# Swin block on Trainium2: values, projection and mixing on 64x64 tiles of the array, key masks moved from VectorE to ScalarE

## The chip, the cores and the metric

The kernel runs on the 8 cores of one Trainium2 chip. Every core does one eighth of the work, with the same program and no exchange with the others. The metric is the device time of the slowest core, in microseconds, as the median of several runs. A profile is taken of one execution; its page describes the slowest core of that execution.

## What is computed

The input x has the shape (4, 128, 128, 48), in 32-bit floats. The reference is one Swin transformer block with windows of 8x8 tokens, 3 heads of 16 channels and a hidden width of 192:

```
h    = layernorm(x) split into windows of 64 tokens
q,k,v = h @ qkv_w + qkv_b                      (48 -> 3 x 48, 3 heads of 16)
attn = softmax(q @ k.T * 16**-0.5 + bias[head]) (64 x 64 per window and head)
x    = x + (attn @ v) @ proj_w + proj_b
out  = x + gelu(layernorm(x) @ fc1_w + fc1_b) @ fc2_w + fc2_b
```

There are 1024 windows, 128 on each core. The mixing of a head is attn @ v; its softmax is divided out afterwards, by a sum that comes out of the same matmul through a column of ones beside v.

## The kernel before

A core works through 4 batches (BATCHES) of two stripes. A batch has 32 windows. These are held as 8 units of four windows: index a is the half of the partitions on the token side, b the other half of a token pair. Two units (e = 0, 1) with their four windows each make a "pair", p; there are 4 pairs in a batch and 16 in all. Each engine has its own instruction stream, written out by hand in an order that interleaves the stages of neighbouring pairs. Semaphores tie the streams together. Nothing is planned by a tool, so the order in the source is the order on each engine.

For one pair the stages are these. TensorE makes the scores on four 64x64 tiles (`scores`, L524). VectorE adds the position bias and takes the row maxima (`top`, L1043, L1048). GpSimd subtracts them (`lower`, L449). ScalarE takes the exponential (`exp`, L812). TensorE turns the probabilities (`turn_probs`, L538, two banks, e = 0 and 1), ScalarE copies them to SBUF (`probs_t_out`, L780, one copy for each e), and TensorE mixes (`mix`, L554). VectorE divides by the sums (`normalise`, L1056, L1062).

Around a batch TensorE also makes Q and K (`project_qk`, L501, 64x64 tiles), V (`project_v`, L510), turns tokens and heads (L489, L561) and projects the heads (`project_heads`, L569). ScalarE copies the results out: `qk_out` (L786), `v_out` (L804), `heads_out` (L834), `tokens_out` (L774). So that one score matmul serves three heads, the keys are spread into k_blocks, once for each head, with the channels of other heads set to zero. In the kernel before, VectorE does this for heads 0 and 1 in one instruction (`mask_k`, L1032) and ScalarE for head 2 (`last_head_k`, L791).

V, mixing and projection contract over all 128 partitions, with outputs on 64: two tiles of 128 rows by 64 columns. This works because v_blocks (L963) and wproj hold zeros where the two windows of a pair of tokens would mix; half of every product is zero. Mixing has its own bank of PSUM, mixed_ps, and V, the projection and the last turn of heads share another, single_ps. An f32 matmul is issued as two instructions, so counts in the profile are twice those in the source; transposes are one each.

The MLP uses the halves of a batch as 8 rounds, r. TensorE turns the normalised tokens (`turn_tokens2`, L577). ScalarE copies them out, three times (`tokens2_out`, L818, L822), VectorE takes the low parts (`tokens2_rest`, L1072), TensorE runs three chunks of fc1 (L587, L593), ScalarE the gelu (L841) and TensorE fc2 (L602), and VectorE adds the result to x (L1114). The MLP of round 0 starts inside the last attention batch. Between the two phases stands a piece of code of its own. In it the projection of the last batch (two calls), the statistics of its rows, fc2 of round 0 and fc1 of round 1 are written out in an order of their own, with the turn of round 2 as its last step.

At the start TensorE runs matmuls on zeros (`keep_warm`, L611, 512 columns each): two ahead of the weights and one behind their first use (L617).

## Time and profile before

| | |
|---|---|
| median of 3 runs | 127.88 us (127.08 to 127.96) |
| the profiled execution on the device | 127.47 us |
| its span on the slowest core, core 0 | 125.6 us (other cores from 123.1) |
| TensorE busy | 108.9 us, 87% |
| VectorE busy | 91.8 us, 73% |
| ScalarE busy | 86.8 us, 69% |
| GpSimd busy | 73.9 us, 59% |
| mask on VectorE (L1032) | 16 instructions, 678 ns each |
| mask on ScalarE (L791) | 16 instructions, 509 ns each |
| V copy (L804) | 16 instructions, 485 ns each |

Times in the rows are microseconds from the start of the span unless marked ns. PE is TensorE's matmuls, PEld its weight loads, DVE VectorE, ACT ScalarE, POOL GpSimd, SP the queue that issues the transfers. PEclk is the clock that TensorE was granted, as a share of full speed. It has two levels here, 1.2 and 2.4 GHz, so a mean of 0.75 is half a stretch at each.

### The profile page before, as it was taken

What the parts mean: (1) busy time and instruction counts of PE and PEld (TensorE: products, weight loads), DVE (VectorE), ACT (ScalarE), POOL (GpSimd) and SP (SyncE); (2) the same over time, 40 slices, a digit from 0 to 9 for tenths busy, and PEclk for the clock granted to TensorE, in tenths of its full rate; (3) what the DMA queues carried; (4) which work ended last, traced back from release to release, by engine and by line L of the source; (5) the groups of instructions that cost most, each with busy time, mean ns of one, the idle gap of its engine ahead of it and who ended that gap; (6) DMA issues with size and microseconds to landing.
All of it is one profiled execution on the core that took longest, in us unless ns stands there. A gap on an engine that the chain in (4) does not pass through costs nothing.

```text
span 125.6 us, 4154 instructions; the slowest of 8 cores (123.1 to 125.6 us)
## 1 busy us (share of the span) xinstructions
PE 108.9 (87%) x1682; PEld 85.9 (68%) x1682; DVE 91.8 (73%) x264; ACT 86.8 (69%) x169; POOL 73.9 (59%) x142
## 2 busy tenths in 40 slices
PE   5747797996999998999989999786973999999990
PEld 2116665873789877888877878675953788888790
DVE  5776276999879996899969799993894428566611
ACT  4023737698689989589895899789464837887710
POOL 7082718766884488655895675889998991000000
PEclk9985559999999999999999999999999599999998
DMA  4999800000000000000000000000001010121113
GB/s 96 182 291 332 317 23 0 0 5 0 0 8 0 3 5 5 0 0 5 3 0 5 5 0 0 5 0 0 5 0 63 0 36 32 63 68 63 36 35 125
DMA packets 3346, 5.70 MB, mean 45 GB/s; under 512 B 256, under 2 KB 2688, under 8 KB 3200
## 3 DMA queue, kind: packets, MB, share of 16 engines
q1 hardware_dynamic: 3328, 5.45, 14.6%
q8 instruction: 13, 0.21, 0.7%
q14 instruction: 5, 0.04, 0.1%
HBM read 3.88 MB, written 1.57 MB: 43 GB/s over the span
## 4 chain that ended last, share of the span: by engine, by line
PE 67%; ACT 11%; DVE 9%; POOL 6%; DMA 3%; issue 2%; SPq 0%; DVEq 0%; POOLq 0%; ACTq 0%
PE probs_t_ps L602 12%; PE scores_ps L524 10%; PE mixed_ps L554 8%; PE probs_t_ps L538 6%; PE single_ps L510 5%; PE pair_ps L501 4%; PE pair_ps L489 4%; PE scores_ps L593 4%; POOL lowered L449 4%; DMA x_in<-x_front 3%; PE scores_ps L587 3%; PE pair_ps L561 3%; ACT qk_t L786 2%; PE pair_ps L577 2%; PE single_ps L569 2%
## 5 line engine op out<-in xcount | busy, mean ns | idle before, releaser
L449 POOL TENSOR_TENSOR lowered<-biased,row_top 128x768 f32<-128x768 f32 x16 | 23.6, 1474 | 18.6 <-DVE row_top L1048 18.6
L1043 DVE TENSOR_TENSOR biased<-scores_ps,other_weights 128x768 f32<-128x768 f32 x16 | 15.3, 955 | 3.9 <-PE scores_ps L524 3.8
L780 ACT ACTIVATE probs_t<-probs_t_ps 128x384 f32<-128x384 f32 x32 | 13.9, 486 | 4.5 <-PE probs_t_ps L538 4.2
L812 ACT ACTIVATE probs<-lowered 128x768 f32<-128x768 f32 x16 | 13.5, 846 | 4.8 <-POOL lowered L449 4.8
L1072 DVE TENSOR_TENSOR tokens_both<-pair_ps,tokens_both 64x512 fp32r<-64x512 f32 x16 | 11.0, 689 | 7.2 <-ACT tokens_both L822 7.1
L554 PE MATMUL mixed_ps<-v_blocks,probs_t 128*64 128x34 f32 x384 | 13.7, 222 | 2.8 <-ACT probs_t L780 2.8
L602 PEld LDWEIGHTS probs_t_ps<-other_weights,hidden 128*64 128x64 f32 x384 | 14.1, 144 | 2.6 <-issue 2.6
L1048 DVE TENSOR_REDUCE row_top<-biased 128x12 f32<-128x768 f32 x16 | 15.3, 953 | 0.6
L554 PEld LDWEIGHTS mixed_ps<-v_blocks,probs_t 128*64 128x64 f32 x384 | 13.0, 138 | 3.8 <-issue 3.2
L524 PE MATMUL scores_ps<-k_blocks,qk_t 64*64 64x192 f32 x256 | 14.8, 348 | 0.6 <-DVE k_blocks L1032 0.6
L602 PE MATMUL probs_t_ps<-other_weights,hidden 128*64 128x48 f32 (+1 forms) x384 | 14.9, 238 | 0.0
L538 PE MATMUL probs_t_ps<-first_weights,probs 128*128 128x128 f32 x96 | 13.7, 278 | 1.2 <-ACT probs L812 1.2
L538 PEld LDWEIGHTS probs_t_ps<-first_weights,probs 128*128 128x128 f32 x96 | 10.5, 141 | 4.6 <-ACT probs L812 3.8
L1032 DVE TENSOR_TENSOR k_blocks<-qk_t,scores_ps 128x512 f32<-128x512 f32 x16 | 10.8, 678 | 2.5 <-ACT qk_t L869 2.5
L331 POOL TENSOR_TENSOR normed<-centred,rstd 128x384 f32<-128x384 f32 x14 | 11.5, 831 | 0.4
L524 PEld LDWEIGHTS scores_ps<-k_blocks,qk_t 64*64 64x64 f32 x256 | 8.5, 137 | 2.2 <-DVE k_blocks L1032 1.0
L1114 DVE TENSOR_TENSOR x<-probs_t_ps,x 128x384 f32<-128x384 f32 x8 | 4.4, 556 | 7.3 <-PE probs_t_ps L602 7.3
L786 ACT ACTIVATE qk_t<-pair_ps 128x1024 f32<-128x1024 f32 x7 | 7.2, 1028 | 3.8 <-PE pair_ps L501 3.8
L822 ACT ACTIVATE tokens_both<-pair_ps 64x512 fp32r<-64x512 f32 x16 | 9.4, 588 | 0.2
L501 PE MATMUL pair_ps<-tokens_t,wqkv 64*64 64x256 f32 (+1 forms) x128 | 9.3, 415 | 0.0
L841 ACT ACTIVATE hidden<-scores_ps 128x512 f32<-128x512 f32 x16 | 8.7, 601 | 0.2
L818 ACT ACTIVATE tokens_high<-pair_ps 128x512 fp32r<-128x512 f32 x8 | 4.8, 604 | 5.6 <-PE pair_ps L577 5.6
(102 smaller groups left out, 217.8 us busy)
## 6 DMA issues: line engine op xcount, KB each, us to landing
x<-x_back SPq DMA_DIRECT2D x1, 1536.0 KB, 12.6
out<-x SPq DMA_DIRECT2D x8, 192.0 KB, 2.0
x_in<-x_front SPq DMA_DIRECT2D x3, 384.0 KB, 8.1
other_weights<-other SPq DMA_DIRECT2D x1, 472.0 KB, 7.8
x_in<-x_front SPq DMA_DIRECT2D x2, 192.0 KB, 3.2
first_weights<-first SPq DMA_DIRECT2D x1, 241.5 KB, 4.3
```

The source lines that it names most:

```text
L331: return eng.tensor_tensor(target[:, :, js, :], window_tokens(source[:, :, :])[:, :, js, :], broadcast(windows(roots[:, :])[:, :, js], 3, ...
L449: pool.tensor_tensor(lowered[:, p % 2, :, :], biased[:, p % 2, :, :], broadcast(row_top[:, p % 2, :], 2, TOK), ALU.subtract).then_inc(lowe ...
L501: mm = pe.matmul(qk_of(bank)[PAD * a:PAD * a + PAD, b, m, columns], wqkv[rows, PAD * m:PAD * m + PAD], tokens_t[rows, quads, TOK * a:TOK * ...
L524: mm = pe.matmul(scores_ps[TOK * b:TOK * b + TOK, a, at:at + HEADS * TOK], qk_t[rows, part, 0, pair, b, TOK * e:TOK * e + TOK], k_blocks[r ...
L538: mm = pe.transpose(probs_t_ps[:, e, 128 * h:128 * h + 128], probs[:, p % 2, e, h, :, :].rearrange("p a t -> p (a t)"), ident)
L554: mm = pe.matmul(mixed_ps[rows, at:at + MIX], probs_t[:, e, h, rows], v_blocks[:, part, 2 * pair + e, h, b, :], start=True, stop=True)
L602: mm = pe.matmul(fc2_ps[half][rows, C2 * m + own.start:C2 * m + own.stop], hidden[:, half, chunk, 128 * m + rows.start:128 * m + rows.stop ...
L780: act.activation(turned_probs_out(e), turned_probs(e), ACT.Copy).then_inc(probs_t_ok, 1)
L812: act.activation(probs[:, p % 2, :, :, :, :].rearrange("p e h a t -> p a (e h) t"), lowered[:, p % 2, :, :].rearrange("p (a eh) t -> p a e ...
L1043: dve.tensor_tensor(biased[:, p % 2, :, :].rearrange("p (ae h) t -> p ae (h t)", h=HEADS), scores_ps[:, :, 0:2 * HEADS * TOK].rearrange("p ...
L1048: dve.tensor_reduce(row_top[:, p % 2, :], biased[:, p % 2, :, :], AX.X, ALU.max).then_inc(max_ok, 1)
L1072: return dve.tensor_tensor(tokens2_both[other, half, a, :], turn2_ps[own, :], tokens2_both[own, half, a, :].bitcast(F32), ALU.subtract)
```

## The change

V, projection and mixing contract over 64 partitions in place of 128, so each of them makes twice as many matmuls, of half the columns, on four tiles of 64x64. V is now held by token rows (v_rows) without zero blocks and the weights for it shrink. Mixing writes into free columns of the two banks of the turned probabilities, so the turn of a pair waits for the heads of the pair before, and mixing waits for both copies of its probabilities. V and the projection share both banks of shared_ps. ScalarE copies V in one instruction.

ScalarE masks the keys of heads 1 and 2, VectorE those of head 0. At the start, 6, 4 and 4 short matmuls on zeros (128 columns) stand ahead of the turn of tokens, ahead of the first Q and K projection and behind it. Between attention and MLP the turn of round 2 and its copies move ahead of the last projection and of fc1 of round 1, and the two last sums of the projection become one.

```diff
-MIX = 2 * HD + 2
+MIX = HD + 1
-QKV = 2 * PAD + C2
+QKV = 2 * PAD + C
-        mixed_ps, single_ps = ps("mixed_ps"), ps("single_ps")
+        shared_ps = ps2("shared_ps")
+        mixed_ps = probs_t_ps[:, :, HEADS * 128:HEADS * 128 + 2 * HEADS * MIX]
+        single_ps = shared_ps[:, 0, :]
...
+        SHORT_TOKENS, SHORT_TURNED, SHORT_PROJECTED = 6, 4, 4
...
-            pool.memset(heads_t[C2:C2 + 1, :, :], 1.0).then_inc(ones_made, 1)
-            pool.wait_ge(ones_made, 1)
+            pool.memset(heads[:, :, :, :, :], 0.0).then_inc(heads_zeroed, 1)
+            pool.wait_ge(heads_zeroed, 1)
+            pool.memset(heads[:, :, :, :, C:C + 1], 1.0).then_inc(ones_made, 1)
...
             def project_v(part):
                 for u in range(UNITS):
-                    for a in range(2):
-                        rows = slice(TOK * a, TOK * a + TOK)
-                        mm = pe.matmul(single_ps[rows, C2 * u:C2 * u + C2], tokens_t[:, UNITS * part + u, rows],
-                                       wqkv[:, 2 * PAD:QKV], start=True, stop=True)
+                    for b in range(2):
+                        for a in range(2):
+                            rows, tokens = slice(PAD * b, PAD * b + PAD), slice(TOK * a, TOK * a + TOK)
+                            mm = pe.matmul(shared_ps[tokens, b, C * u:C * u + C],
+                                           tokens_t[rows, UNITS * part + u, tokens], wqkv[rows, 2 * PAD:QKV],
+                                           start=True, stop=True)
...
             def turn_probs(p):
 
+                wait(pe, heads_ok, p)
                 wait(pe, probs_ok, p + 1)
...
-                wait(pe, heads_ok, p)
+                wait(pe, probs_t_ok, 2 * p + 2)
                 for e in range(2):
-
-                    wait(pe, probs_t_ok, 2 * p + e + 1)
                     for h in range(HEADS):
                         at = MIX * (HEADS * e + h)
-                        for b in range(2):
-                            rows = slice(TOK * b, TOK * b + TOK)
-                            mm = pe.matmul(mixed_ps[rows, at:at + MIX], probs_t[:, e, h, rows],
-                                           v_blocks[:, part, 2 * pair + e, h, b, :], start=True, stop=True)
+                        for a in range(2):
+                            for b in range(2):
+                                rows, queries = slice(TOK * a, TOK * a + TOK), slice(TOK * b, TOK * b + TOK)
+                                mm = pe.matmul(mixed_ps[queries, a, at:at + MIX], probs_t[rows, e, h, queries],
+                                               v_rows[rows, part, b, 2 * pair + e, h, :], start=True, stop=True)
...
+            def keep_warm_short(matmuls):
+                for _ in range(matmuls):
+                    pe.matmul(single_ps[:, 0:128], warm_zeros[:, 0:128], warm_zeros[:, 0:128], start=True, stop=True)
...
             keep_warm(WARM_AFTER)
+            keep_warm_short(SHORT_TOKENS)
             pe.wait_ge(first_pads, 1)
...
                 turn_tokens(half)
+            keep_warm_short(SHORT_TURNED)
...
             project_qk(pair_ps, 0, 2, 2).then_inc(qk_mm, 1)
+            keep_warm_short(SHORT_PROJECTED)
...
-            wait(pe, heads_t_ok, 2 * BATCHES)
-            project_heads(mixed_ps, 0)
-            project_heads(single_ps, 1)
-
             wait(pe, tokens2_t_ok, 2)
             wait(pe, tokens2_block_ok, 2)
+            wait(pe, normed2_ok, 3)
+            turn_tokens2(2)
+
+            wait(pe, heads_t_ok, 2 * BATCHES)
+            project_heads(0)
+            project_heads(1, HALF * C)
+
             for chunk in range(CHUNKS):
                 fc1_chunk(1, 1, chunk)
-
-            wait(pe, normed2_ok, 3)
-            turn_tokens2(2)
...
-            def last_head_k(part, pair):
-                act.activation(k_blocks[:, part % 2, pair, :, :, HEADS - 1, :].rearrange("p b e t -> p (b e) t"),
-                               qk_t[:, part % 2, 1, pair, :, :].rearrange("p b (e t) -> p (b e) t", e=2),
-                               ACT.Copy, scale=k_mask[:, HEADS - 1:HEADS]).then_inc(last_k_ok, 1)
+            def last_heads_k(part, pair):
+                for h in range(1, HEADS):
+                    ins = act.activation(k_blocks[:, part % 2, pair, :, :, h, :].rearrange("p b e t -> p (b e) t"),
+                                         qk_t[:, part % 2, 1, pair, :, :].rearrange("p b (e t) -> p (b e) t", e=2),
+                                         ACT.Copy, scale=k_mask[:, h:h + 1])
+                ins.then_inc(last_k_ok, 1)
...
             heads_out(single_ps, 2 * BATCHES - 1)
+            wait(act, turned2, 3)
+            tokens2_out(0)
             for chunk in range(CHUNKS):
                 gelu(1, 1, chunk)
-            wait(act, turned2, 3)
-            tokens2_out(0)
...
+            def add_last_proj():
+                tokens = x2_batch(BATCHES - 1).rearrange("p a j c -> p a (j c)")
+                dve.wait_ge(proj_mm, 2 * BATCHES)
+                dve.tensor_tensor(tokens, shared_ps[:, :, 0:WIN * C], tokens, ALU.add).then_inc(x2_ok, 2)
...
             add_bias(0)
-            add_proj(BATCHES - 1, mixed_ps, 0)
+            tokens2_rest(2, 0)
+            add_last_proj()
             late_stats(BATCHES - 1, 0)
-            add_proj(BATCHES - 1, single_ps, 1)
             late_stats(BATCHES - 1, 1).then_inc(stats_ok, 1)
...
             add_mlp(0, 0)
-            tokens2_rest(2, 0)
```

## Rows read from the trace of the kernel before

**Rows 1.** The list of cores: span and mean granted clock.

```profile
core 0: 125.6 us, clock 0.942
core 1: 124.1 us, clock 0.959
...
core 7: 124.2 us, clock 0.982
```

**Rows 2.** Stretches of core 0: length, busy time (instructions) by engine, PEclk, DMA.

```profile
9.38:14.72 5.34, 3.92 (x40) 3.15 (x40) 2.77 (x18) 2.53 (x5) 2.73 (x11) 0.50 1.03 344
14.72:20.85 6.13, 5.35 (x65) 3.46 (x65) 3.22 (x4) 3.01 (x7) 2.77 (x6) 0.66 0.13 48
...
49.10:65.86 16.76, 16.21 (x299) 13.33 (x296) 14.69 (x38) 14.05 (x29) 11.63 (x20) 1.00 0.01 2
93.55:96.20 2.65, 0.00 (x2) 0.00 (x1) 2.14 (x6) 1.76 (x4) 2.42 (x7) 1.00 0.22 74
96.20:101.73 5.53, 5.53 (x60) 4.50 (x61) 1.38 (x2) 3.24 (x6) 5.20 (x8) 0.69 0.01 3
101.73:105.66 3.93, 3.93 (x61) 3.31 (x61) 2.71 (x4) 3.25 (x6) 2.20 (x3) 1.00 0.16 50
```

**Rows 3.** The same view of core 2, its first stretches.

```profile
8.91:13.40 4.49, 2.60 (x42) 2.15 (x41) 2.77 (x18) 2.43 (x5) 1.88 (x10) 1.00 1.03 352
13.40:18.84 5.44, 3.43 (x64) 2.33 (x64) 3.39 (x4) 3.00 (x7) 3.60 (x7) 1.00 0.36 138
18.84:23.10 4.26, 4.25 (x71) 3.45 (x71) 3.98 (x14) 2.99 (x7) 3.18 (x4) 1.00 0.00 0
```

**Rows 4.** The same view of core 5, the stretch that answers to core 2's third.

```profile
18.47:24.07 5.60, 5.60 (x70) 4.93 (x71) 3.89 (x14) 3.92 (x8) 3.19 (x4) 0.70 0.00 0
```

**Rows 5.** The timeline of TensorE on core 0 in the second batch: start, length, instructions.

```profile
50.78 0.88 PE L538 MATMUL probs_t_ps<-first_weights,probs 128*128 128x128 f32 x6
51.58 0.88 PE L510 MATMUL single_ps<-wqkv,tokens_t 128*64 128x96 f32 x16
52.29 0.84 PE L554 MATMUL mixed_ps<-v_blocks,probs_t 128*64 128x34 f32 x24
53.07 0.88 PE L524 MATMUL scores_ps<-k_blocks,qk_t 64*64 64x192 f32 x16
...
57.88 1.19 PE L489 MATMUL pair_ps<-first_weights,normed 128*128 128x128 f32 x8
```

**Rows 6.** Timeline: TensorE's matmuls from 53.06 to 53.10, its weight loads from 53.06 to 53.15.

```profile
53.07 0.39 PE L524 MATMUL scores_ps<-k_blocks,qk_t 64*64 64x192 f32 x4
...
53.06 0.21 PEld L524 LDWEIGHTS scores_ps<-k_blocks,qk_t 64*64 64x64 f32 x8
```

**Rows 7.** The chain that ended last, in order of time: start, length, what.

```profile
62.95 1.03 ACT qk_t L786
...
65.04 0.89 PE mixed_ps L554 x24
...
88.23 1.73 PE probs_t_ps L602 x48
```

**Rows 8.** The timeline of ScalarE on core 0, second batch and begin of the MLP.

```profile
51.36 0.87 ACT L780 ACTIVATE probs_t<-probs_t_ps 128x384 f32<-128x384 f32 x2 [1.36 <-PE probs_t_ps L538]
...
56.65 1.07 ACT L834 ACTIVATE heads_t<-pair_ps 96x512 f32<-96x512 f32 x2
...
60.20 0.51 ACT L791 ACTIVATE k_blocks<-qk_t,first_weights 128x256 f32<-128x256 f32 x1
60.60 1.08 ACT L774 ACTIVATE tokens_t<-pair_ps 128x512 f32<-128x512 f32 x2
...
93.65 0.60 ACT L818 ACTIVATE tokens_high<-pair_ps 128x512 fp32r<-128x512 f32 x1
```

**Rows 9.** Core 7: a stretch by engine, and the last keep_warm in TensorE's timeline.

```profile
91.00:101.00 10.00, 7.35 (x72) 5.84 (x71) 5.02 (x15) 6.09 (x13) 9.36 (x17) 0.83 0.07 21
...
7.61 1.91 PE L611 MATMUL single_ps<-warm_zeros 128*128 128x512 f32 x2
```

121 lines of the change are left out of this document (56 added, 65 removed).

## The prediction, made before the changed kernel was run

> **What bounds the kernel now.** On the page I read the busy shares and the 40 slices first: TensorE is the busiest engine, ScalarE and VectorE come next, and the granted clock falls to half speed early and once more late. The list of cores comes next [rows 1]. The slowest, core 0, has the lowest mean clock, so the time is partly a matter of which core gets the most low stretches. The stretches by engine [rows 2, 3] separate the two things: a full batch takes 16.76 us at full clock with 16.21 us of TensorE, while core 0 ran its first two stretches at 0.50 and 0.66 and core 2 did the same work at 1.00 in 0.85 and 0.69 us less. Then the order of TensorE's blocks in a batch [rows 5], nearly gapless but for one place: the mixing of the third pair. The chain of waits [rows 7] leaves TensorE there for ScalarE, from qk_t at 62.95 to mixing at 65.04. ScalarE's own order [rows 8] shows why it is the second engine of the loop: its instructions stand close together, and TensorE's turn of tokens at 57.88 starts right behind its heads_t (56.65 + 1.07), the Q and K projection behind its tokens_t (60.60 + 1.08).
>
> **The sum is made against the profiled execution**: 127.47 us on the device, 125.6 us of span on core 0, so 1.87 us around the span. The median of the runs is 127.88, 0.4 above it.
>
> **Tiles: V, projection, mixing.** Mixing was 24 instructions on two tiles, 12 deep in each, 0.78 us from its start to the start of the scores behind it [rows 5]; it becomes 48 on four tiles of half the rows and half the columns, again 12 deep in each. Four tiles of 64x64 do start together: four score matmuls lie in the 40 ns after 53.06, and eight weight loads in 90 ns [rows 6]. With 34 columns or fewer the depth sets the time, at 0.065 us a step, so I take 0.70 us: 0.78 less a change of tile shape ahead of the scores, which now run on the same tiles. Bounds: 0.55 (columns halve it partly) and 1.56 (time goes with the number of instructions, rival B). V and the projection are 8 deep before and after, 96 columns becoming 48: from 0.71 to 8 x 0.065 = 0.52 us. That gain does not arrive. Mixing now starts only after both copies of probs_t, as its output lies in both banks of probs_t_ps. The turn of the probabilities starts at 50.78, ScalarE's two copies run 51.36 to 52.23 [rows 5, 8], so mixing can start at 52.36 where it started at 52.29. A quarter of a batch thus goes from 1.51 + 0.78 to 1.58 + 0.70 us: nothing. The turn of the probabilities now waits for the heads of the pair before. VectorE makes these within 0.7 us of a mixing and a whole block of scores stands between, so that wait costs 0 (bound 0.1); behind it on TensorE stand V and mixing.
>
> **ScalarE.** Per batch four calls of last_heads_k make two activations in place of one: 0.51 us each, 0.40 from start to start (60.20 to 60.60 [rows 8]). Two v_out make one activation of 128x384 (0.49) in place of two. Net +0.6 us a batch, but what counts is where. The v_out savings lie just before a wait for turned probabilities and are lost in it. The added masks lie in three chains:
> - before heads_out, whose end starts the turn of tokens (57.72, then 57.88 [rows 5, 8]): +0.40, less 0.12 as v_out no longer delays probs_t, +0.25 taken;
> - before tokens_out, whose end starts the Q and K projection (61.68): +0.40;
> - between qk_out and the copies of probs_t, inside the stall: +0.40 for the mask and +0.38 for the second copy, less what mixing saves behind it, +0.60 taken. Mixing started 2.09 us after qk_out and took 0.89 [rows 7]; it will start 2.85 after it and take 0.70, so 3.55 against 2.98.
> The head of a batch gains 0.14, once, where scores follow mixing without a change of tile shape; more the exp behind it does not let through. So a batch [rows 2] grows by 0.25 + 0.40 + 0.60 - 0.14 = 1.1 us. Two batches (n = 1 and 2) do this; the first has no heads_out and a shorter quarter and gets +0.85; its opening, where two ScalarE masks (0.40 + 0.51) replace one VectorE mask of 0.68 (page) on the way to the first scores, +0.2. Together +3.25. VectorE's mask falls to about 0.38 (bounds 0.3 and 0.68) sixteen times; VectorE waits for TensorE in the loop, so this saving is worth 0 (bound -0.3 a batch).
>
> **The last batch and the begin of the MLP.** In the last batch heads_out, tokens2_out and the mask push the turns of pairs 13 and 14 by 0.4 to 0.5, but its first fc1 waits for VectorE's tokens2, which hardly moves: +0.25. Behind it the last mixing waits for both copies, +0.15: +0.4, less 0.14 at the head of the batch. Then comes the reordering. TensorE idles 2.65 us from 93.55 to 96.20 [rows 2]: it waits for VectorE's tokens2 of round 2, which ScalarE fed only from 93.65 [rows 8], behind three gelu. With the turn ahead of the projection it is issued at about 90.4 (88.23 + 1.73 for fc2 [rows 7], 0.4 late); ScalarE's copies and VectorE's halves end 3.15 us later, as they did (96.20 less a turn at 93.05), and by then fc1 of round 1 is done too: the idle time falls from 2.65 to about 0.1, and two projections give 0.25. The three gelu that ScalarE now runs behind the copies come as their fc1 does, at no cost (bound 0.5). VectorE pays: add_last_proj, the statistics and the first MLP sum, some 3.3 us, now stand between these halves and the next, which end 0.6 after TensorE wants them. Net -2.55 - 0.25 + 0.6 + 0.4 = -1.8 us. The first store on SP's queue leaves 3 us later; only the end waits for it. The statistics are 1.2 us later for GpSimd, which has over 1 us of slack before TensorE needs the last norm; 0 (bound 0.5). All parts without the clock: 3.25 - 0.14 - 1.8 = **+1.3 us** on every core.
>
> **The clock.** Late: 5.53 us at 0.69 for what takes 3.93 at 1.00 [rows 2], 1.6 us on core 0, and core 7 shows the same late drop [rows 9]; with the idle time gone, so is this. Front: cores that are warm when the weights come (0, 1, 4, 5, 6) gain from the short matmuls, core 0 up to 1.5 us [rows 2, 3]. But core 7, and two more like it, are cold when they come: the last keep_warm takes 1.91 us on core 7, to 9.5, so that the first turn, ready by then, stands right behind it [rows 9]. There twelve instructions of a quarter of these columns come on top: all cold 12 x 0.24 = 2.9, all warm half of that; I take 1.7, near the warm end, since keep_warm itself should raise the clock soon behind it, less 0.1 for a weight transfer that is 10% smaller. The other two groups of short matmuls, 16 x 0.12 = 1.9 us, lie in the waits for tokens_t and k_blocks, 1.9 us on core 2 [rows 3] and longer by the second mask: 0.1. VectorE's and GpSimd's memsets of the front change by under 0.3 us net of what goes and lie in waits for data: 0 (bound 0.3). The shorter V also lengthens the idle time ahead of the first turned probabilities. After 2.0 us of it in 5.44 core 2 kept its clock, and core 5, in the same place, went low: 4.26 against 5.60 us for the next stretch [rows 3, 4]; bounds 0 and 1.34, I take 0.4, as it must hit the slowest core to count.
> So core 0: 125.6 + 1.3 - 1.5 - 1.6 + 0.4 = 124.2, core 7: 124.2 + 1.3 - 1.6 + 1.7 + 0.4 = 126.0. Slowest 126.0, on the device **127.9 us**; 128.0 with the 0.1 of the other groups.
>
> **Rivals.**
> A, faster: the front stays warm everywhere and nothing is held up by the short matmuls. Then core 1, with little to gain early, is last: 124.1 + 1.3 - 1.0 = 124.4, 126.3 on the device; if masks too are half hidden, 125. For it: five of eight cores were warm in time. Against: core 7 and its like.
> B, slower: time goes with the number of instructions. Mixing would take 48 x 0.0325 = 1.56 us, V 32 x 0.044 = 1.42 (from 0.71 for 16 [rows 5]); 16 x 0.78 + 16 x 0.71 = +24 us, 152; where only mixing does so and by half, +6, 134. Against it: the four starts in 40 ns [rows 6]. The Trainium skill, page "TensorEngine Tiling (Array Packing)", section Performance Considerations, speaks against this change: each matmul has about 60 cycles of overhead, and one should not take a tiling factor from a dimension that is already small. By that rule, with its cycles at the full clock of 2.4 GHz and no overlap of tiles, an estimate for mixing would be 48 x 25 ns = 1.2 us, and for the whole 128.0 + 16 x 0.5 = 136.
> C, slower: ScalarE's stall lowers the clock inside the loop. TensorE would idle 0.4 us before the Q and K projection and 1.6 us before mixing, in 4 us. It decides where one low stretch falls into the loop of the core that is last: 1.3 to 1.6 us each, one or two of them, 129.3 to 131. For: core 5's drop after 2.0 us of idle time in 5.44. Against: core 2 kept its clock with the same pattern, and the loop is busier around it.
> That the change does nothing is excluded: instruction counts change.
>
> **Chances.** Forecast 0.50 (its own range 126.8 to 129.4), A 0.22, C 0.20, B 0.08. About 1% is what this kernel's measurement can tell from no change, here 126.6 and 129.2. Faster: most of A and a sliver of the forecast, 0.23. Slower: B, C and the upper end of the forecast, 0.31. Same 0.46. The range from 126.0 to 130.2 leaves out B, the lower end of A and the upper part of C, together 0.2.
>
> **What would show it.** In a full batch: 17.9 us where it was 16.76, mixing at 0.70 with 48 instructions, qk_out to mixing 2.85, and ScalarE above TensorE in the chain of waits. Late: no idle time over 1 us between the third and fourth turn of tokens2, clock 1.00. Front: on some core the first turn after 10.5 us. The forecast is wrong if a batch stays under 17.2 us (masks hidden), if mixing takes over 1.0 us, or if every core turns its first tokens by 9.6.

## The result, and the profile after

The changed kernel takes **135.71 us** (median of 4 runs, 134.16 to 136.25) where the kernel before took 127.61 us beside it (127.08 to 127.96): a ratio of 1.058, 95% interval 1.045 to 1.072. That is outside the range of the prediction, and on the side of rival C, but beyond its end too. The profiled execution is one of 136.25 us on the device; its slowest core spans 134.4 us at a mean clock of 0.911. The execution of 135.88 us also has its slowest core at 0.911, with a span of 134.0 us.

A median here is over all executions of a kernel, while a ratio leaves out those that fell in a slower state of the chip (for the changed kernel the ratio gives 135.05 us), and the traces of the changed kernel, of e2, e7 and e9 are of such executions, so what is read from them below is what cores of both dies (0 to 3 and 4 to 7) show, unless one core is named.

The list of cores of the kernel after:

```profile
core 0: 131.7 us, clock 0.948
core 1: 134.4 us, clock 0.911
core 2: 131.0 us, clock 0.948
core 3: 132.0 us, clock 0.932
...
core 5: 129.5 us, clock 0.947
```

Before, the clocks of the three cores shown were 0.942 to 0.982 [rows 1]. Now no core is above 0.948, and the shortest, core 5, is 3.9 us longer than the slowest was. The loss has two parts, then: one that all cores pay, and one that goes with the clock.

The stretches of core 1 after, cut at the first turned probabilities, at the scores that begin batches 1, 2 and 3, at the turn of pair 12, at the last mixing and at the first and third fc2 (start:end; length; busy time of TensorE, its weight loads, VectorE, ScalarE, GpSimd; granted clock; DMA share; GB/s):

```profile
21.61:36.99 15.38, 12.90 (x252) 10.50 (x256) 10.33 (x33) 10.50 (x24) 8.64 (x16) 0.73 0.01 3
36.99:57.13 20.14, 18.42 (x464) 14.37 (x464) 13.55 (x37) 14.43 (x29) 11.47 (x20) 0.86 0.02 3
57.13:74.94 17.81, 16.08 (x469) 12.78 (x466) 13.93 (x38) 14.67 (x32) 11.56 (x20) 1.00 0.02 4
74.94:80.73 5.79, 5.62 (x155) 4.45 (x150) 4.75 (x9) 3.89 (x9) 3.91 (x7) 1.00 0.01 3
80.73:95.97 15.24, 13.06 (x317) 10.24 (x315) 12.94 (x49) 13.27 (x28) 11.51 (x24) 1.00 0.01 3
95.97:98.71 2.74, 1.89 (x52) 1.50 (x52) 1.41 (x4) 2.47 (x5) 2.42 (x6) 0.71 0.00 0
98.71:112.61 13.90, 13.60 (x194) 11.48 (x193) 8.50 (x26) 8.56 (x16) 8.60 (x16) 0.81 0.10 31
```

Two things are to be seen. The batch at clock 1.00 takes 17.81 us, 1.05 more than the 16.76 of [rows 2]; TensorE is busy for 16.08 of them, so the added time is idle time. And four of the seven stretches are not at 1.00. The other cores show where the clock falls. Windows of cores 3 and 5 after, over the first turned probabilities, the third batch's stall, and the last mixing (same columns):

```profile
core 3: us, PE busy (x) PEld busy (x) DVE busy (x) ACT busy (x) POOL busy (x), PEclk, DMA share, GB/s
19.00:27.00 8.00, 6.57 (x123) 5.18 (x124) 4.76 (x15) 4.22 (x8) 5.25 (x8) 0.68 0.01 3
69.00:76.00 7.00, 5.53 (x170) 4.24 (x168) 4.39 (x12) 6.46 (x14) 5.01 (x14) 1.00 0.01 2
93.00:99.00 6.00, 4.18 (x87) 3.30 (x88) 3.08 (x14) 5.34 (x10) 5.52 (x13) 1.00 0.00 0
...
core 5: us, PE busy (x) PEld busy (x) DVE busy (x) ACT busy (x) POOL busy (x), PEclk, DMA share, GB/s
19.00:27.00 8.00, 7.99 (x118) 6.67 (x118) 5.33 (x21) 3.96 (x9) 3.93 (x5) 0.57 0.01 3
69.00:76.00 7.00, 6.85 (x180) 5.07 (x174) 4.12 (x9) 4.51 (x10) 3.91 (x7) 0.76 0.01 2
93.00:99.00 6.00, 5.39 (x120) 4.96 (x120) 2.77 (x5) 2.84 (x6) 5.84 (x7) 0.72 0.01 3
```

In the first window all eight cores are at 0.57 to 0.69; before, only cores 5 and 6 were low in that place, at 0.82. Six cores go low in the second (0.76), as core 5 does, and seven in the third; core 3 instead lost its clock after the stalls of the first and second batches. Before, no core went low in batches 1 and 2, which took 16.8 to 16.9 us each, as in [rows 2].

### The profile page after: what moved, and what is told of

Read it like the earlier page. It is cut to its first block, busy times and chain, and to the rows that moved or that the text cites. A ratio compares the mean times of both kernels' runs of the same rounds, so it can differ in the third digit from the quotient of the medians.

```text
span 134.4 us, 5483 instructions; the slowest of 8 cores (129.5 to 134.4 us)
## 1 busy us (share of the span) xinstructions
PE 115.5 (86%) x2350; PEld 92.1 (69%) x2350; DVE 87.4 (65%) x261; ACT 89.3 (66%) x177; POOL 73.6 (55%) x143
## 3 DMA queue, kind: packets, MB, share of 16 engines
HBM read 3.83 MB, written 1.57 MB: 40 GB/s over the span
## 4 chain that ended last, share of the span: by engine, by line
PE 55%; ACT 21%; DVE 13%; DMA 4%; issue 3%; POOL 1%; SPq 1%; DVEq 0%; ACTq 0%
PE probs_t_ps L607 10%; PE probs_t_ps L557 7%; ACT probs_t L792 6%; ACT k_blocks L804 6%; PE probs_t_ps L542 6%; PE pair_ps L502 5%; DMA first_weights<-first 4%; PE scores_ps L527 4%; PE pair_ps L490 4%; PE pair_ps L582 3%; DVE tokens_both L1081 3%; PE scores_ps L598 3%; DVE stats L971 3%; PE shared_ps L620 2%; PE shared_ps L512 2%
## 5 line engine op out<-in xcount | busy, mean ns | idle before, releaser
L557 PE MATMUL probs_t_ps<-v_rows,probs_t 64*64 64x17 f32 x768 | 15.3, 216 | 6.1 <-ACT probs_t L792 5.9
L557 PEld LDWEIGHTS probs_t_ps<-v_rows,probs_t 64*64 64x64 f32 x768 | 13.9, 145 | 8.2 <-ACT probs_t L792 4.6
L542 PE MATMUL probs_t_ps<-first_weights,probs 128*128 128x128 f32 x96 | 14.9, 296 | 2.7 <-ACT probs L823 1.2
L607 PEld LDWEIGHTS probs_t_ps<-other_weights,hidden 128*64 128x64 f32 x384 | 14.7, 149 | 2.5 <-issue 2.5
L542 PEld LDWEIGHTS probs_t_ps<-first_weights,probs 128*128 128x128 f32 x96 | 11.6, 152 | 6.3 <-issue 4.2
L607 PE MATMUL probs_t_ps<-other_weights,hidden 128*64 128x48 f32 (+1 forms) x384 | 15.6, 243 | 0.0
L804 ACT ACTIVATE k_blocks<-qk_t,first_weights 128x256 f32<-128x256 f32 x32 | 14.5, 505 | 0.2
L1062 DVE RECIPROCAL inv_sum<-probs_t_ps 128x12 f32<-128x12 f32 x16 | 3.7, 232 | 16.2 <-PE probs_t_ps L557 16.1
L527 PEld LDWEIGHTS scores_ps<-k_blocks,qk_t 64*64 64x64 f32 x256 | 9.3, 144 | 2.2 <-DVE k_blocks L1039 1.3
L1039 DVE TENSOR_TENSOR k_blocks<-qk_t,scores_ps 128x256 f32<-128x256 f32 x16 | 6.6, 412 | 3.7 <-ACT qk_t L880 3.5
```

The source lines that it names most:

```text
L527: mm = pe.matmul(scores_ps[TOK * b:TOK * b + TOK, a, at:at + HEADS * TOK], qk_t[rows, part, 0, pair, b, TOK * e:TOK * e + TOK], k_blocks[r ...
L542: mm = pe.transpose(probs_t_ps[:, e, 128 * h:128 * h + 128], probs[:, p % 2, e, h, :, :].rearrange("p a t -> p (a t)"), ident)
L557: mm = pe.matmul(mixed_ps[queries, a, at:at + MIX], probs_t[rows, e, h, queries], v_rows[rows, part, b, 2 * pair + e, h, :], start=True, s ...
L607: mm = pe.matmul(fc2_ps[half][rows, C2 * m + own.start:C2 * m + own.stop], hidden[:, half, chunk, 128 * m + rows.start:128 * m + rows.stop ...
L804: ins = act.activation(k_blocks[:, part % 2, pair, :, :, h, :].rearrange("p b e t -> p (b e) t"), qk_t[:, part % 2, 1, pair, :, :].rearran ...
```

## What the parts cost, read from undisturbed stretches

Each length below is that of the stretch at clock 1.00, on whichever core shows it so; they agree among cores within 0.05 us.

| stretch | before | after | difference | predicted |
|---|---|---|---|---|
| first turned probabilities to scores of batch 1 | 11.46 | 12.20 | +0.74 | +0.85 |
| batch 1, batch 2 | 16.77, 16.76 | 17.84, 17.81 | +1.07, +1.05 | +1.1 each |
| scores of batch 3 to turn of pair 12 | 5.74 | 5.79 | +0.05 | -0.14 |
| turn of pair 12 to last mixing | 14.31 | 15.24 | +0.93 | +0.4, with the next line |
| last mixing to first fc2 | 2.25 | 2.29 | +0.04 | |
| first fc2 to third fc2 | 14.18 | 12.01 | -2.17 | -2.2 |

The sum is +1.7 us. The clock adds the rest. Core 1 after against core 0 before is 8.8 us: 1.7 of parts, 0.8 by which its first turned probabilities come later (21.61 against 20.85), and low stretches of 3.2 us in the first batch (15.38 against 12.2), 2.3 in batch 1 (20.14 against 17.84) and 2.3 around the first fc2 (2.74 and 13.90 against 2.29 and 12.01), less the 1.5 of the late low stretch that core 0 had before.

The stall that ScalarE makes, core 2 after, timeline (start, length, engine, line, operation; in brackets TensorE's idle time and who ended it):

```profile
49.48 1.02 ACT L798 ACTIVATE qk_t<-pair_ps 128x1024 f32<-128x1024 f32 x1 [0.48 <-PE pair_ps L502]
50.54 0.91 ACT L804 ACTIVATE k_blocks<-qk_t,first_weights 128x256 f32<-128x256 f32 x2
51.35 0.85 ACT L792 ACTIVATE probs_t<-probs_t_ps 128x384 f32<-128x384 f32 x2
...
52.25 0.89 PE L557 MATMUL probs_t_ps<-v_rows,probs_t 64*64 64x17 f32 x48 [1.42 <-ACT probs_t L792]
...
52.97 0.85 PE L527 MATMUL scores_ps<-k_blocks,qk_t 64*64 64x192 f32 x14
```

Mixing starts 2.77 us after qk_out (2.09 before [rows 7]; 2.85 predicted) and the scores follow 0.72 us behind its start (0.70 predicted). So 48 matmul instructions on four tiles fit in the time of 24 on two, and the wait grew from 0.54 us to 1.42. In the first batch the same wait is 2.12 us where it was 1.35.

In the groups of the profile's page, VectorE's mask takes 0.41 us (about 0.38 was predicted), and ScalarE's masks are 32 at 0.51:

```profile
L804 ACT ACTIVATE k_blocks<-qk_t,first_weights 128x256 f32<-128x256 f32 x32 | 14.5, 505 | 0.2
L1039 DVE TENSOR_TENSOR k_blocks<-qk_t,scores_ps 128x256 f32<-128x256 f32 x16 | 6.6, 412 | 3.7 <-ACT qk_t L880 3.5
```

## The experiments

The edits lengthen the undisturbed stretches by 1.7 us in all; the rest goes with the clock. Two theories of that were put on record first. Theory I: the longer idle time lowers the clock, whatever the tiles. Theory T: the small tiles lower it. From e6 on a third is tested, that it takes both, idle time ahead of mixing and small tiles. Other places for the time are ScalarE's masks and the opening. The kernel before, run beside each experiment, had medians of 127.4 to 127.9. In the code below, `...` in a line stands for index lists that are left out, and a line of `...` for lines left out.

**e1, the masks alone.** The kernel before with ScalarE's second mask, and VectorE masking head 0 alone.

```
-                act.activation(k_blocks[..., HEADS - 1, :], qk_t[...], scale=k_mask[:, HEADS - 1:HEADS])
+                for h in range(1, HEADS):
+                    ins = act.activation(k_blocks[..., h, :], qk_t[...], scale=k_mask[:, h:h + 1])
...
```

> The kernel before with one part of the change alone: ScalarE masks the keys of heads 1 and 2, VectorE those of head 0. Both theories: a batch of about 17.9 us (16.77 before), since the mask chains do not depend on the tiles. Theory I (idle time lowers the clock: the longer stall before the mixing of the third pair is enough): low stretches inside the loop, as in the changed kernel (at about 70 us on most cores), and 133 to 136 us. Theory T (the small tiles lower it: V, projection and mixing on 64x64 tiles keep the clock down even where TensorE is busy): granted clock as before, 0.95 to 0.99, no low stretch in the loop, and the sum of the masks alone, 127.6 + 3.3 = about 131 us.

Measured: 133.0 us, ratio 1.041 (1.036 to 1.047). Its full batches take 17.68 and 17.80 us at clock 1.00. So the added masks alone account for the whole price of a batch, and the tiles for none of it. The time is 2 us above the 131 of theory T: the undisturbed stretches grow by 3.2 us, but all eight cores, not four, now have the late low stretch (15.6 to 15.8 us from the first fc2 to the third), and the slowest, core 4, also starts late (first turned probabilities at 21.64) and is the one core that goes low in the loop (19.08 for 17.68 in batch 1). Theory I had expected that on most cores.

**e2, the tiles alone.** The changed kernel with masks, opening and order of the MLP as before; only the sum of the last two projections stays merged.

```
-                for h in range(1, HEADS):
+                for h in range(HEADS - 1, HEADS):
...
-        SHORT_TOKENS, SHORT_TURNED, SHORT_PROJECTED = 6, 4, 4
+        SHORT_TOKENS, SHORT_TURNED, SHORT_PROJECTED = 0, 0, 0
...
```

> The changed kernel with the masks of before, without the short matmuls and with the order of before between attention and MLP: V, projection, mixing on 64x64 tiles alone (with them the one-instruction V copy, the wait for both copies of probs_t, and the last two projection sums as one). Theory I: stall as before or up to 0.3 us longer, clock as before, 127 to 128 us. Theory T: a batch near 16.8 us, but low stretches that the kernel before does not have, the first one after the start twice as long (6.8 us where core 5 had 3.4), and 129 to 132 us.

Measured: 132.05 us, 1.035 (1.031 to 1.040). Undisturbed, a batch is 16.79 us, as before. But 7 of 8 cores went low at 30 to 33 us, and batch 1 took 18.15 to 18.4 there. The last batch takes 15.23 us for 14.31 up to the last mixing, as in the changed kernel, and all eight cores go low around the last mixing, at 88 to 92 us, where before none did. In the stall of the first batch e1 and e2 have the same idle time. Core 2 of e1, the timeline's row of the third mixing and the window behind it:

```profile
30.61 0.89 PE L554 MATMUL mixed_ps<-v_blocks,probs_t 128*64 128x34 f32 x24 [1.74 <-ACT probs_t L780]
...
29.50:37.50 8.00, 6.88 (x129) 5.77 (x130) 5.21 (x11) 6.56 (x15) 5.39 (x8) 1.00 0.02 4
```

Core 2 of e2, the same two:

```profile
31.20 0.89 PE L557 MATMUL probs_t_ps<-v_rows,probs_t 64*64 64x17 f32 x48 [1.73 <-ACT probs_t L793]
...
29.50:37.50 8.00, 6.30 (x170) 5.11 (x174) 5.32 (x8) 4.88 (x12) 5.74 (x9) 0.79 0.01 3
```

After 1.74 us of idle time the clock of the wide kernel stayed at 1.00, on 7 of 8 cores; after 1.73 us that of the tiled one fell, on 7 of 8. The idle time alone does not decide.

**e3, the change with the masks of before.** The first line pair of e2's diff, with VectorE masking heads 0 and 1 again.

> The changed kernel with the masks of before (VectorE heads 0 and 1, ScalarE head 2), all else kept. Takes the mask's cost out of the change. Theory I: nearly the whole loss goes, 126 to 127 us with the gain of the reordered begin. Theory T: the 3.3 us of the chains go and only some of the low stretches, 129 to 131 us.

Measured: 130.94 us, 1.030 (1.025 to 1.035), under the changed kernel by 4.8 us by the medians and 3.6 by the ratios. Seven cores are low at the first turned probabilities (about 2.8 us each) and again from 32 to 35 us on (1.3 to 1.6).

**e4, the new begin of the MLP alone.** The kernel before, with the turn of tokens2 ahead of the projection, the copies ahead of the gelu and VectorE's low parts ahead of the last sums.

```
             wait(pe, tokens2_block_ok, 2)
+            wait(pe, normed2_ok, 3)
+            turn_tokens2(2)
             wait(pe, heads_t_ok, 2 * BATCHES)
             project_heads(mixed_ps, 0)
...
-            wait(pe, normed2_ok, 3)
-            turn_tokens2(2)
...
```

> The kernel before with the reordered begin of the MLP alone: the turn of round 2, its three copies and its two low halves ahead of the last projection and of fc1 of round 1. By the sum of the prediction: the idle time of 2.65 us ahead of the fourth turn of tokens2 falls under 0.5 us, the next one grows by 0.6, and the late low clock stretch goes on the cores that had it: -2.2 us on every core, -3.8 us on core 0, 124 to 125.5 us. If the late low stretch has another cause, it stays and the time is 125.5 us.

Measured: **124.97 us**, 0.980 (0.976 to 0.985): faster than both kernels. Stretches of core 2, the last from the first fc2 to the third:

```profile
70.49:84.81 14.32, 12.86 (x198) 10.45 (x196) 13.40 (x50) 13.06 (x27) 10.68 (x20) 1.00 0.01 1
87.06:99.31 12.25, 11.65 (x162) 9.69 (x161) 9.41 (x28) 9.06 (x17) 10.55 (x16) 1.00 0.11 34
```

12.25 us at full clock where it was 14.18, and 15.7 with the low stretch that four cores had there before. No core has it now. This part of the change is worth close to what was predicted: 1.9 us for 2.2, and the late 1.5 for 1.6.

**e5, the change without the short matmuls.** The second line pair of e2's diff, nothing else.

> The changed kernel without the short matmuls at the start (0, 0, 0 in place of 6, 4, 4), all else kept. Prediction's view (they cost up to 1.7 us on cores that start cold, gain up to 1.5 on others): 134 to 135.5 us. Rival (they raise the clock too early, so that it falls for 6.8 us at the first turned probabilities, where the kernels without them had it low before and high there): from that turn to the fifth scores 12.4 us where the changed kernel takes 14.6, and 132.5 to 134 us.

Measured: 133.61 us, 1.049 (1.042 to 1.055), so the short matmuls cost the changed kernel 2.1 us by the medians and 1.3 by the ratios. Without them the stretch from the first turned probabilities to the scores of batch 1 is 12.28 to 12.45 us on all eight cores; with them it was 14.5 to 15.4. Core 2 of e5, in the window that was at 0.57 to 0.69 in the changed kernel:

```profile
19.00:27.00 8.00, 6.41 (x160) 4.97 (x154) 6.55 (x23) 5.49 (x13) 5.63 (x9) 1.00 0.01 3
```

In the opening itself both of the prediction's terms are there. Without the short matmuls the first turn of tokens starts at 8.9 to 10.1 us, with them at 9.2 to 11.8; from it to the first turned probabilities it is 11.0 to 11.8 us without and 9.8 with, on every core. So the first turned probabilities come 0.6 us earlier with them on the mean of the cores, and the low stretch behind takes more than that.

**e8, the short matmuls on top of e4.**

```
             keep_warm(WARM_AFTER)
+            keep_warm_short(6)
...
+            keep_warm_short(4)
...
+            keep_warm_short(4)
```

The second stands behind the turn of tokens, the third behind the first Q and K projection.

> The kernel before with the reordered begin of the MLP (124.97 us) and the short matmuls at the start (6, 4, 4), on the tiles and masks of before. If the early low stretches go and none comes in their place: 123.5 to 124.5 us. If the clock falls at the first turned probabilities instead, for 3.4 us as on two cores of the kernel before, and cold starts pay for the matmuls: 125 to 126.5 us.

Measured: 126.4 us, 0.989 (0.985 to 0.993), 1.4 over e4 by the medians and 1.1 by the ratios. Three cores (0, 3, 7) are low behind their first turned probabilities, 12.8 us for 11.47; in e4 none is. Their mean clock from 19 to 27 us is 0.79; in the changed kernel it was 0.57 to 0.69. But the slowest core of the profiled execution, core 6 with 124.1 us, is none of the three. Its first turned probabilities come at 22.77 us, 1.5 later than on the slowest core of e4, which is nearly the whole difference of the two profiled executions (126.01 and 124.44). What stands ahead of them:

```profile
10.28 2.77 PE L615 MATMUL single_ps<-warm_zeros 128*128 128x128 f32 x12
12.84 1.50 PE L489 MATMUL pair_ps<-first_weights,normed 128*128 128x128 f32 x8
```

The first turn of tokens stands right behind twelve instructions that take 2.77 us; in e4 it starts by 10.02 us on every core. This is the cost that the prediction put on a core that is cold when the weights come (2.9 us at most, 1.7 taken).

**e6, the stalls filled.** The changed kernel with five short matmuls ahead of the project_heads that stands before the third mixing, and in the first batch behind the wait that stands there.

```
                 else:
                     wait(pe, x2_ok, 2 * n - 1)
+                    keep_warm_short(5)
                     project_heads(1)
```

> The changed kernel with five short matmuls on zeros (128x128, about 1.2 us) added in each batch where TensorE waits 1.4 to 2.1 us for ScalarE ahead of the mixing of the third pair. They stand in waiting time, so a batch stays 17.8 us. If the low stretches in the loop come from this idle time together with the small tiles, those at about 70 us and after 34 us go: 132 to 134 us. If they do not depend on it: 135.5 us as before.

Measured: 131.88 us, 1.033 (1.025 to 1.041): 3.8 us off the changed kernel by the medians and 3.3 by the ratios, by adding work. Core 2 was low at its first turned probabilities in both traces; it spans 131.0 us after and 128.7 here. That four cores here show no low stretch between the first turned probabilities and the scores of batch 1 (12.2 us) is not the doing of the filling, which stands behind that place. Stretches of core 1 from its first turned probabilities:

```profile
19.16:31.34 12.18, 10.85 (x262) 8.70 (x266) 9.87 (x33) 10.03 (x22) 8.42 (x15) 1.00 0.01 3
31.34:49.15 17.81, 17.20 (x478) 13.96 (x477) 13.55 (x37) 14.66 (x32) 11.71 (x21) 1.00 0.02 4
49.15:66.96 17.81, 17.20 (x479) 13.95 (x476) 13.93 (x38) 14.66 (x32) 11.56 (x20) 1.00 0.02 4
66.96:72.75 5.79, 5.62 (x155) 4.44 (x149) 4.74 (x9) 3.89 (x9) 3.91 (x7) 1.00 0.02 6
72.75:88.54 15.79, 13.93 (x327) 11.30 (x326) 12.94 (x49) 13.32 (x28) 12.00 (x26) 1.00 0.01 2
```

A batch still takes 17.81 us, with 1.1 us more of TensorE's busy time in it: the fill runs inside the wait. No core is low between 29 and 88 us. In the last batch, where the stall is short, the fill itself costs 0.55 (15.79 for 15.24).

**e7, V on two wide tiles.** e2 with 96 columns per matmul of V and its copy in two activations; mixing stays small.

```
-                            mm = pe.matmul(shared_ps[tokens, b, C * u:C * u + C], tokens_t[rows, ..., tokens], ...)
+                        mm = pe.matmul(shared_ps[rows, 0, C2 * u:C2 * u + C2], tokens_t[:, ..., rows], ...)
```

> The kernel with the tiles alone (masks, start and order of before), but V made again on two tiles of 128x64 with 96 columns (V copied in two instructions); mixing and projection stay on four tiles. The first batch then has mixing alone on small tiles. If mixing (17 columns) is what keeps the clock down: the low stretch at about 32 us stays on most cores and the time is 131.5 to 132.5 us, as with the tiles alone (132.05). If V (48 columns) does it: it goes on most cores, 130 to 131 us.

Measured: 133.27 us, 1.042 (1.035 to 1.049). All eight cores are low at 30 to 33 us, as in e2. So the small V is not needed for it. The time is above both ranges; batch 2 takes 16.97 to 17.54 us here where it took 16.79 in e2.

**e9, the heads of pair 14 early.** The changed kernel with one call moved on VectorE.

```
             add_proj(BATCHES - 2, 1)
+            normalise(pairs - 2)
             late_stats(BATCHES - 2, 0)
             late_stats(BATCHES - 2, 1).then_inc(stats_ok, 1)
-            normalise(pairs - 2)
```

> The changed kernel with one step moved: in the last batch VectorE makes the heads of pair 14 ahead of the 16 statistics of batch 2, not behind them. Theory (the turn of the last probabilities now waits for these heads): from the start of the turn of pair 12's probabilities to the start of the last mixing 14.6 to 14.8 us where it was 15.24, the idle time ahead of that turn falls from 0.33-0.54 to about 0, the time falls by 0.4 to 0.6 us, to about 135.2. Rival (that idle time comes from something else, the fc1 or the turn of tokens2 in front of it): no change of the 15.24, or the statistics, 0.6 us later, hold up GpSimd's last norm and the end is up to 0.6 us later.

First the place in the changed kernel. VectorE of core 2 after:

```profile
88.97 0.56 DVE L1092 TENSOR_TENSOR x<-shared_ps,x 128x384 f32<-128x384 f32 x1
89.44 1.84 DVE L971 BATCH_NORM_STATS2 stats<-x 128x6 f32<-128x48 f32 x16
...
91.45 0.36 DVE L1071 TENSOR_TENSOR heads<-probs_t_ps,inv_sum 128x192 f32<-128x192 f32 x1
```

and TensorE of the same core:

```profile
88.37 0.89 PE L557 MATMUL probs_t_ps<-v_rows,probs_t 64*64 64x17 f32 x48
...
91.86 0.87 PE L542 MATMUL probs_t_ps<-first_weights,probs 128*128 128x128 f32 x6 [0.33 <-DVE heads L1071]
93.37 0.89 PE L557 MATMUL probs_t_ps<-v_rows,probs_t 64*64 64x17 f32 x48 [0.64 <-ACT probs_t L792]
```

The mixing of pair 14 is over at 89.3, but its heads are made at 91.45, behind sixteen statistics; the turn of the last probabilities starts only when they are there. With the call moved, TensorE of core 2 of e9:

```profile
92.22 0.60 PE L582 MATMUL pair_ps<-first_weights,normed 128*128 128x128 f32 x4
92.65 0.82 PE L542 MATMUL probs_t_ps<-first_weights,probs 128*128 128x128 f32 x6
94.11 0.89 PE L557 MATMUL probs_t_ps<-v_rows,probs_t 64*64 64x17 f32 x48 [0.64 <-ACT probs_t L792]
```

The turn now follows without a gap, and the stretch from the turn of pair 12 to the last mixing is 14.67 to 14.70 us on all cores, from 15.24. The time is 135.24 us (133.03 to 136.55), 0.5 under the changed kernel, which is within the spread of the executions and shows nothing by itself; what shows the 0.55 us is the stretch.

**e10, the tiles mended.** All of the change but its masks and its short matmuls, with the stalls of batches 0 to 2 filled as in e6 and the heads early as in e9.

> The four tiles and the new order of the MLP's begin, with the masks of before, none of the short matmuls of the opening, five short matmuls in the stall before the third mixing of batches 0 to 2, and the heads of pair 14 ahead of the statistics. Theory (the small tiles cost nothing themselves; they cost by the low stretches that follow the stall, and by the heads' wait): no low stretch between 28 and 90 us on any core, batches of 16.8 us, 14.7 us for the last batch's part, slowest core near 123.5, 125.2 to 126.2 us on the device, within 1 us of the kernel before with only the new order (124.97). Rival (small tiles keep the clock low by themselves, whatever stands in the stall): low stretches of 3.4 to 6.8 us in the loop stay on half of the cores or more, 128 to 131 us.

Measured: **125.18 us**, 0.979 (0.973 to 0.986), level with e4. Core 2 from its first turned probabilities to its last mixing:

```profile
18.69:30.09 11.40, 10.40 (x262) 8.44 (x265) 10.78 (x34) 8.80 (x19) 7.75 (x15) 1.00 0.01 4
30.09:47.05 16.96, 16.61 (x478) 13.65 (x477) 14.39 (x37) 13.28 (x27) 12.45 (x21) 1.00 0.02 4
47.05:63.85 16.80, 16.58 (x479) 13.68 (x477) 14.76 (x38) 13.25 (x27) 11.62 (x20) 1.00 0.02 4
63.85:69.64 5.79, 5.62 (x155) 4.44 (x149) 5.02 (x9) 3.61 (x6) 3.91 (x7) 1.00 0.01 3
69.64:84.17 14.53, 12.56 (x318) 9.97 (x316) 13.34 (x49) 12.44 (x26) 10.98 (x21) 1.00 0.01 3
```

No core is low between 28 and 87 us. Once the clock is held and the heads come in time, four tiles cost nothing that these runs can tell, and bring nothing.

**e11, only the first stall filled.** e2 with five short matmuls in the first batch's stall.

```
                 if first:
                     wait(pe, weights_ok, 1)
+                    keep_warm_short(5)
```

> The four tiles alone (masks, order and opening of before), with five short matmuls in the first batch's stall only; the stalls of batches 1 and 2 stay open. Theory (it is that first stall, 1.73 us on core 2, that lowered the clock at 30 to 33 us on 7 of 8 cores): those low stretches go, batch 1 takes 16.9 us where it took 18.1 to 18.4, the time is 130.6 us where the four tiles alone took 132.05. Second possibility: the low stretch only moves on, to the stall of batch 1 or 2 at about 50 or 68 us, and the time stays at 131.5 to 132.5. Rival (the stall has nothing to do with it): low stretches at 30 to 33 us as before the filling.

Measured: 129.97 us, 1.017 (1.010 to 1.025), 2.1 us under e2. The first stall falls from 1.73 us to 0.49 and no core is low at 30 to 33 us; batch 1 takes 16.96 to 16.99 on all eight. The stalls of batches 1 and 2, 1.03 us each and unfilled, lowered no clock. So it was that one stall, in this kernel.

**e12, a third activation in each mask call.** e1 with one more activation of the same size into a buffer that nothing reads, so that wide tiles meet a stall as long as that of the changed kernel.

```
+                act.activation(spare[:, part % 2, pair, ...], qk_t[...], scale=k_mask[:, 0:1])
                 for h in range(1, HEADS):
```

> The kernel before with the masks split as in the change, and a third activation of the same size in each call on ScalarE, which writes to a buffer that nothing reads. It lengthens TensorE's stall before the third mixing by 0.4 us more, to about 2.1 / 1.3 / 1.3 us on core 2, as long as in the changed kernel (2.12 / 1.42 / 1.42), but with the mixing on two wide tiles of 34 columns. Theory (idle time and small tiles together lower the clock): low stretches in the loop on at most 2 of 8 cores, batches of 18.7 to 18.9 us, time 136.0 us from length alone. Rival (idle time alone): low stretches at 30 to 37 us or near 52 and 70 on 4 cores or more, and a slowest core 1.5 to 3 us later again, 137.5 to 139.

Measured: 137.5 us, 1.077 (1.070 to 1.084). Core 2, the third mixing, the window around it, and the third mixing of batch 2:

```profile
32.84 0.99 PE L555 MATMUL mixed_ps<-v_blocks,probs_t 128*64 128x34 f32 x24 [2.15 <-ACT probs_t L781]
...
29.50:37.50 8.00, 5.86 (x75) 3.86 (x68) 4.91 (x8) 5.33 (x12) 4.32 (x10) 0.79 0.00 1
...
72.34 0.89 PE L555 MATMUL mixed_ps<-v_blocks,probs_t 128*64 128x34 f32 x24 [1.33 <-ACT probs_t L781]
```

Six of eight cores are low there, so the rival holds for the first stall: 2.15 us lower the clock with wide tiles too. The stalls of 1.33 us lowered none. The claim that it takes small tiles falls. What is left is that e1 and e2, which differ in the tiles and share the stall, came out seven cores to one on opposite sides.

**e13, the whole change mended, masks kept.** e10 with ScalarE's masks.

> The whole change, masks included, without the short matmuls of the opening, with five short matmuls in the stall before the third mixing of batches 0 to 2, and with the heads of pair 14 ahead of the statistics; it differs from the mended tiles (125.18) by ScalarE's masks alone. Theory (the masks cost their place in the chain and nothing else, 0.8 us in the first batch, 1.0 us in each of two, 0.1 to 0.4 in the last): batches of 17.8 us, no low stretch between 28 and 85 us, 128.0 to 128.6 us. Rival (the longer chain also brings low stretches, so that masks cost more than 3.4 us together): low stretches in the loop on 3 cores or more, 129.5 to 131.5 us.

Measured: 129.36 us (127.97 to 131.34, 10 runs), 1.012 (1.008 to 1.015). In the profiled execution, of 127.97, the loop is as the theory has it. Core 2:

```profile
33.71:51.51 17.80, 17.19 (x478) 13.95 (x476) 13.56 (x37) 14.65 (x32) 11.69 (x21) 1.00 0.02 4
...
75.10:89.78 14.68, 12.84 (x318) 10.26 (x316) 12.95 (x49) 13.27 (x28) 11.04 (x22) 1.00 0.01 3
```

with no core low behind 27 us up to the last fc2. But the median lies 0.8 us above the theory's range, and 4.2 above e10, where the undisturbed stretches explain 2.8. The remaining 1.4 us stand in executions that have no trace. In one of them, of 129.91 us, the slowest core spans 128.1 us at a mean clock of 0.996, so there it is a later start; for the others, most of which have their slowest core at 0.98 to 0.99, it stays open.

## Why the prediction missed

**The mechanics of the loop were right.** The batch, the first batch, the stall, the 48 matmul instructions, VectorE's mask and the reordering came within 0.2 us of their terms, as the table shows. Rival B falls: 0.72 us for mixing against its 1.56. The Trainium skill, page "TensorEngine Tiling (Array Packing)", section Performance Considerations, by which the whole would have come to about 136, is near the time that was measured, but not by its reason: with the stalls filled, the full batches of e10 have the same 48 instructions for each mixing and take 16.8 to 17.0 us.

**The step that failed is the clock**, in three of its terms.
- "the first turned probabilities ... I take 0.4": all eight cores went low there, for 2.3 to 3.2 us each (14.5 to 15.4 against 12.2), beyond the upper bound of 1.34. That bound was core 5's one low stretch, on wide tiles [rows 4]. The short matmuls have a part in it, but not alone: with them three to eight cores of a trace went low there (three in e6 and e8, seven in e3 and e9, all in the changed kernel), without them none (e5) to three (e12). The terms of the opening itself, a gain of up to 1.5 us on some cores and a cost of 1.7 on a cold one, are both to be seen (e5, e8). That the short matmuls cost 1.3 to 2.1 us in the changed kernel, near the 1.7 of the cold core, is luck: its slowest core turned its first probabilities at 21.61 us, no later than the slowest of e5 (21.86), and lost the time in the low stretch behind.
- "with the idle time gone, so is this": seven cores were low at 94 to 99 us, for 1.5 to 2.3 us more, at other idle times than the one removed: 0.33, 0.64 and 0.84 us around the last mixing. In e4, on wide tiles, the sentence is true. In e6 most of it goes with the fill and in e13 all of it.
- Rival C, given 0.20, is what happened, with one or two low stretches in the loop on every core (1.57 us on six of them before the turn of pair 12, 7.36 for 5.79; 2.3 on core 1). Its time was too low because it counted these on top of a forecast that had the other two terms at 0.4 and at 0. The argument against it, "core 2 kept its clock with the same pattern", took one core's pass for a property of the pattern.

**A second step failed by 0.5 us**: "VectorE makes these within 0.7 us of a mixing ... so that wait costs 0 (bound 0.1)". That holds for fifteen pairs of sixteen. For pair 14 VectorE has an addition and sixteen statistics ahead of the heads, as can be read in the code before; the new wait stands in front of the turn that the last mixing needs. e9 takes 0.55 us of 0.93 back. Of the other 0.4, 0.3 is that the last mixing waits for both copies of probs_t, 1.51 us after the turn where it was 1.20; 0.15 had been taken.

**The account.** From the changed kernel, by medians: short matmuls -2.1 (e5), stalls filled -3.8 (e6), heads early -0.5 (e9); together 6.4, and e13, which does the three, is 6.35 lower. By ratios times 127.6 us the first two are 1.3 and 3.3 and e13 is 6.0 lower, with 1.7 us of uncertainty on the changed kernel's own ratio; so the sum closes within that, and its closing to 0.1 by the medians is chance. ScalarE's masks are the next 4.2 (e10), of which 2.8 is chain. e10 then stands 0.2 from e4, so the only gain of the change that the runs show is the begin of the MLP.

**What stays open** is why a given stall lowers the clock. In the changed kernel the first stall of 2.12 us passed on six cores without a drop, and the third, of 1.42, brought one on those six; in e5 and e9 2.12 us ahead of the same mixing brought one on two cores and on one. On small tiles 1.73 us did so on seven (e2), seven (e3) and eight (e7). On wide tiles 1.74 us did so on one (e1), 2.15 us on six (e12), and 1.33 or 1.35 us never (e12 and the kernel before). The length of the stall does not order these, nor does the tile size. What each core's TensorE did before the stall differs among these kernels, and no run varies that alone. That with a stall filled the clock held behind it was seen each time it was tried (e6, e10, e11, e13). The Trainium skill, page "TensorE: Matmul & The Clock Gate", section Part 1: The HAM clock gate, says that how many slow matmuls a kernel starts with differs from run to run. The rows here agree as far as they go, from core to core within one execution: before, core 0 ran its first two stretches at 0.50 and 0.66 [rows 2] where core 2 ran at 1.00 [rows 3]. The low stretches in the loop are alike in that they lie at the same block on most cores of a kernel, but not on all.

## What to carry to other kernels

In this kernel, lengthening a wait that TensorE already had cost its length and, on some cores, a low stretch of 1.3 to 1.6 us besides. The time of eight cores is that of the core with the most of them, so the sum for such an edit needs a second term with a chance and a bound of its own, and the bound is not what one core shows in one trace. Where a wait can't be shortened, a few matmuls of zeros inside it, on a bank that is free, cost nothing here when the wait was longer than they were, and the clock held behind them; in a shorter wait they cost 0.55 us (e6). In the opening the same matmuls delayed the first turn on cores that were still slow, and the clock then fell behind them on more cores. When a wait on an engine is moved ahead, look up every item in front of the result that it waits for, in the order of the engine that makes it, and do so for the last batch by itself: what held for fifteen of sixteen pairs cost 0.55 us on the sixteenth.

## What the runs showed of the hardware

- Forty-eight matmul instructions of 64x64 by 17 columns on four tiles took 0.72 us from their start to the next block's, 15 ns each; 24 of 128x64 by 34 columns on two tiles took 0.78 [rows 5]. Twice the number at half the columns left the time nearly the same.
- The same place of the program lost more to the clock with small tiles: where a core went low at the first turned probabilities, 1.3 us on wide tiles (12.8 for 11.47 in e8, mean clock 0.79 from 19 to 27 us), 2.8 on small ones (14.3 for 11.47 in e3; core 2 there is at 0.63).
- Filling the first batch's stall of 2.12 or 1.73 us with five short matmuls left no core low behind it, on 32 of 32 cores (e6, e10, e11, e13). Unfilled, it was followed by a low stretch on one to eight of eight cores, in every kernel with a stall of 1.73 us or more there.
- Added matmuls made the kernel 3.8 us faster in one place (e6) and 1.1 to 2.1 us slower in another (e5, e8). In the first they stood in a stall of the loop, in the second ahead of the opening's first blocks.
